# Loads behind the last router step: rows and weights by turns, and register loads without bounds

## The chip, the cores and the metric

The kernel runs on one core of a Trainium2 chip. The metric is the device time of one execution in microseconds (us); the smaller the better. Engines are named as the profile names them: PE is TensorE, DVE is VectorE, ACT is ScalarE, POOL is GpSimd, SP is SyncE, which only issues DMAs here.

## What is computed

The reference is one block of a vision transformer on 8 sequences of 512 tokens and one class token each, 128 channels wide. Attention over two 64-channel halves of the input makes the tokens, a class token is put in front, then

```python
h = _L0_tok_ref(x, ...)                         # four small attentions per sequence
h = jnp.concatenate([cls_tok, h], axis=1)
h = h + _L0_attn_ref(_layernorm(h), Wq, Wk, rel_content_bias)   # 8 heads, sigmoid weights
h = h + _L0_ffn_ref(_layernorm(h), Wr, br, W1, b1, W2, b2)      # 8 experts, top 2
```

and in the last step, with `xf` the 4104 tokens:

```python
vals, idx = jax.lax.top_k(softmax(xf @ Wr + br), 2)
cw = (one_hot(idx, 8) * vals[..., None]).sum(axis=1)
out = sum over e of cw[:, e] * (relu(xf @ W1[e] + b1[e]) @ W2[e] + b2[e])
```

## The kernel before

The attention goes sequence by sequence. Behind the attention of each sequence a router (`ROUTE`, steps `mix` to `pos`) picks two experts for each token, and POOL scatters each token's normalised row twice into a DRAM tensor `Xs`, into the places of its two experts (L575). The expert work then runs over 72 tiles of 128 rows: tiles 0 to 48 are full tiles that become known while later sequences are still in the router, tiles 49 to 55 are the last, partly filled tiles of experts 0 to 6, tile 56 that of expert 7, and tiles 57 to 71 are the remaining full tiles. The number of full tiles that are known after each sequence is `STAGES`, and `PARTIAL` is 49. `schd` is the last step of the tile table that DVE works out behind each router (`scha` to `schd`, L883 to L914).

One expert tile `i` takes these steps. SP loads its 128 rows from `Xs` into one of `RBUF` = 8 buffers `fr` (step `ldr`, `tile_rows`, L466 and L467) and its expert's weights, 578 KB, from a DRAM copy `fwd` into one of `FBUF` = 6 ring buffers `fw` (step `ldw`, `tile_weights`, L479 and L481). PE transposes the rows (step `ft`, L1272) and DVE copies them to `fx` (L1062). PE multiplies by W1 (step `fu`, L1280), ACT makes `hs` of it (L707), PE multiplies by W2 (step `fy`, L1285), DVE adds the bias and weighs the rows (`ys`, L1069 and L1071), and POOL scatters them to a DRAM tensor `Z` (L612). PE's steps are interleaved: `fu` of a tile, then `fy` of the tile ahead of it, then `ft` of the next but one.

Which tile and which expert a load is for is only known on the chip. So SP reads an address from the tile table `sched` into a register (`value_load`, L466 and L479), and the DMA uses it. With `min_val` and `max_val` given, instructions that bound and assert the value stand behind the load.

Two waits on SP matter. A row load of tile `i` waits until the scatter of tile `i - 8` has landed (`sc_done`), since that scatter reads its row buffer. A weight load waits until DVE has read the result of the `fy` that used its ring buffer last. SP works through its list in order, so whatever stands behind a waiting load waits too.

Before the partly filled tiles can be loaded, the places behind each expert's last row must be blank: `blanks` writes 128 blank rows for each of the 8 experts, with an address from a register each (L487 and L488). It stands ahead of the last `schd`, and the row load of tile 49 waits for all of it (L464) and, by the `schd` ahead of it, for the last router scatter (L504). The weights of tiles 49 to 55 don't go through the ring: `kept_weights` loads experts 0 to 6 into the free tile `qk` as soon as the attention is done with it, and PE's `fu` of these tiles reads them from there (`W<-fx,qk` in the trace).

The order of all engines is one list, `PLAN`. `plan` weaves streams of steps by planned times (`SPANS`) and step lengths (`LENGTH`, `LONG`), and `with_loads` puts `ldr` and `ldw` between the steps: before, it loads rows up to 8 tiles and ring weights up to 6 tiles beyond the number `done` of `fy` steps. Behind the last `fy` the 8 sequences are read back from `Z`, summed on DVE and written out.

Of the kernel before, what the change touches and what calls it, by code (L numbers as in the profile page):

```python
# [8 lines left out]
B, L, C = 8, 512, 64  # L9
# [5 lines left out]
EX, F = 8, 512  # L15
# [31 lines left out]
FBUF, RBUF, YBUF = 6, 8, 4  # L47
# [80 lines left out]
LENGTH = {'k': 2.5, 'q': 2.0, 'v': 3.6, 'max': 0.25, 'neg': 2.5, 'shift': 5.5, 'rcp': 0.33, 'exp': 2.32, 'av': 0.73, 'ot':  # L128
          0.0, 'norm': 3.0, 'ln1': 5.0, 'xT': 3.0, 'xp': 3.06, 'tk': 0.82, 'tq': 0.82, 'qp': 0.59, 'kp': 1.05, 'tanh': 1.08,
          'use': 8.0, 'at': 0.94, 'mix': 1.66, 'mid': 1.28, 'lnb': 5.6, 'yT': 2.55, 'logits': 2.72, 'topa': 1.96, 'topb':  # L130
          2.18, 'topc': 6.2, 'topd': 5.02, 'rank': 1.1, 'pos': 2.54, 'scha': 0.19, 'schb': 1.0, 'schc': 1.92, 'schd': 0.92,
          'cls': 11.78, 'clp': 1.4, 'setup': 3.15, 'ft': 2.69, 'fu': 2.07, 'fy': 1.9}
LONG = {('v', 1): 4.0, ('max', 7): 3.6, ('av', 0): 0.0, ('av', 2): 0.48, ('av', 4): 0.0, ('av', 6): 0.0, ('av', 7): 3.0,
        ('tanh', 2): 0.0, ('tanh', 4): 0.0, ('tanh', 8): 0.0, ('tanh', 10): 0.1, ('tanh', 12): 0.0, ('tanh', 14): 0.0,
        ('kp', 1): 3.4, ('v', 2): 6.32, ('v', 7): 1.36, ('exp', 0): 3.3, ('exp', 2): 0.86, ('tanh', 1): 6.0, ('qp', 4): 0.2,
        ('qp', 1): 0.26, ('kp', 7): 14.62, ('v', 6): 3.46, ('kp', 6): 3.52, ('qp', 6): 6.08, ('kp', 5): 4.22, ('tanh', 0):
        0.0, ('tanh', 3): 0.2, ('tanh', 5): 0.0, ('tanh', 6): 0.28, ('tanh', 7): 0.0, ('tanh', 9): 0.0, ('tanh', 11): 0.0,
        ('tanh', 13): 0.0, ('tanh', 15): 0.0, ('use', 6): 3.5, ('av', 14): 5.9, ('av', 5): 0.8, ('max', 15): 2.15, ('qp',
        15): 5.1, ('exp', 15): 2.2, ('v', 10): 0.0}
SPANS = {'first': (-0.695, -0.22), 'setup': (-0.512, -0.064), 'proj': (-0.034, 0.518), 'heads': (0.205, 1.029), 'tokens':  # L140
# [110 lines left out]


def weights_at(i):
    return i if i < PARTIAL else i - EX + 1
# [40 lines left out]
def build(nc, A):  # L295
    with ExitStack() as ctx:
# [3 lines left out]
        def sem(name):  # L300
            return ctx.enter_context(nc.semaphore(name))
# [74 lines left out]
        qh, ql, kh, kl = (qk[:, k, :, :] for k in range(4))  # L376
        S, S0 = AC, Y
# [29 lines left out]
        beyond_ready, fk_in = sem("beyond_ready"), sem("fk_in")  # L407
# [5 lines left out]
        def weights_of(i):  # L413
            return fk[:, i - PARTIAL, :] if kept(i) else fw[:, weights_at(i) % FBUF, :]
# [30 lines left out]
        def _(sp):  # L445
# [12 lines left out]
            def tile_rows(i):  # L458

                k = i % RBUF  # L460
                if i >= RBUF:
                    sp.wait_ge(sc_done[k], 16 * (i // RBUF))
                if i == PARTIAL:
                    sp.wait_ge(blank_done, 16 * EX)  # L464
                at = NT + (NFULL + i - PARTIAL if PARTIAL <= i < PARTIAL + EX else full_at(i))
                row = sp.value_load(sched[0:1, at:at + 1], min_val=0, max_val=DUMMY)  # L466
                sp.dma_start(fr[:, k, :], Xs[bass.ds(row, TILE), :]).then_inc(fr_in[k], 16)  # L467

            def tile_weights(i):

                r = weights_at(i)
                k = r % FBUF
                if r >= FBUF:
                    before = r - FBUF
                    wait_read(sp, ("fy", before if before < PARTIAL else before + EX - 1, B))
# [5 lines left out]
                sp.dma_start(fw[:, k, :], src).then_inc(fw_in[k], 16)  # L481
# [604 lines left out]
        def _(pe):  # L1086
# [58 lines left out]
            for s in PLAN:  # L1145
# [192 lines left out]
```

## Time and profile before

| | us |
|---|---|
| median of 3 runs | 761.44 |
| lowest and highest | 761.05 and 762.59 |
| the profiled execution's own time | 762.46 |
| its span, first to last instruction | 760.5 |

The span and what lies around it make the profiled time: 762.46 - 760.5 = 1.96 us. The profile of it gives busy times by engine, the chain of work that ended last, followed back from the last instruction, waits, and the instructions in order of time. All times below are us from the span's start. The part at stake lies between 650 and 740 us: until 662 the last routed tokens, then the blanks and the table, from 677 tiles 49 to 71, and from 737 the reading back and the sums.

### The profile page before, as it was taken

To read this page: it belongs to the slowest core of one execution; us is meant where nothing else is said; L and a number is where in the kernel's file an instruction comes from. 1 tells how busy PE (TensorE), PEld (TensorE's weight loads), DVE (VectorE), ACT (ScalarE), POOL (GpSimd) and SP (SyncE) were. 2 spreads that over 40 slices of the span, in tenths; PEclk is the share of its full clock that TensorE was granted. 3 is DMA by queue.
4 is the path that set the end of the run, shared out by engine and by line. 5 is a ranking of instruction groups with operands and counts; after the bars stand their busy time and mean duration, and the time that the engine had idled before them with its cause. 6 is when DMAs were issued, how large, how long until landed. Compare 5 with 4: busy or idle time off the path is not lost.

```text
span 760.5 us, 12658 instructions
## 1 busy us (share of the span) xinstructions
PE 646.8 (85%) x3950; PEld 410.3 (54%) x3950; DVE 386.1 (51%) x1187; ACT 447.8 (59%) x907; POOL 169.4 (22%) x202
## 2 busy tenths in 40 slices
PE   5888898798879879997999889988999997778760
PEld 2464435443634455365546654664558666778750
DVE  5446406832683476257535763476337634723225
ACT  4526864866487468656775577557756663434430
POOL 1000001013004000421042104220423453544330
PEclk8578799699979988998899879996999999979995
DMA  9400000000000701221122212221224559846948
GB/s 252 113 1 15 0 1 1 15 6 24 14 1 29 216 14 36 71 77 53 39 68 81 86 39 63 77 81 36 64 65 137 164 168 345 268 126 197 291 130 324
DMA packets 35759, 72.02 MB, mean 95 GB/s; under 512 B 7092, under 2 KB 18910, under 8 KB 35696
## 3 DMA queue, kind: packets, MB, share of 16 engines
q1 hardware_dynamic: 29680, 60.05, 26.1%
q0 software_dynamic: 4416, 8.48, 3.2%
q10 hardware_dynamic: 1600, 2.70, 1.0%
q8 instruction: 33, 0.54, 0.3%
q14 instruction: 30, 0.25, 0.1%
HBM read 60.03 MB, written 16.42 MB: 101 GB/s over the span
## 4 chain that ended last, share of the span: by engine, by line
PE 66%; ACT 11%; issue 8%; DVE 7%; DMA 3%; POOL 3%; SPq 1%; POOLq 0%; ACTq 0%; DVEq 0%
PE W L1220 12%; PE W L1280 9%; ACT W L644 8%; PE W L1285 8%; PE AC L1232 7%; PE Y L1242 6%; PE W L1141 3%; PE W L1143 2%; PE W L1142 2%; PE W L1191 2%; POOL Xs L575 2%; PE W L1159 2%; PE W L1168 2%; PE W L1163 2%; DVE nm L942 2%
## 5 line engine op out<-in xcount | busy, mean ns | idle before, releaser
L652 ACT ACTIVATE te<-W 128x1024 f32<-128x1024 f32 x128 | 125.6, 1029 | 36.6 <-PE W L1220 36.4
L1220 PE MATMUL W<-qk 64*128 64x512 f32 x768 | 119.0, 439 | 8.7 <-issue 5.3
L612 POOL DMA_INDIRECT Z<-ys,fr x72 | 72.3, 1004 | 239.3 <-DVE ys L1071 226.0
L707 ACT ACTIVATE hs<-W,fw 128x128 f32<-128x128 f32 x260 | 74.4, 370 | 74.6 <-PE W L1280 74.5
L1220 PEld LDWEIGHTS W<-qk 64*128 64x128 f32 x768 | 73.1, 199 | 47.5 <-issue 21.1
L644 ACT ACTIVATE W<-W,nm 128x512 f32<-128x512 f32 x128 | 85.2, 687 | 9.8 <-DVE nm L942 9.8
L1280 PE MATMUL W<-fx,fw 128*128 128x128 f32 x520 | 75.4, 290 | 16.8 <-issue 9.9
L575 POOL DMA_INDIRECT Xs<-rows,posu x64 | 61.7, 964 | 117.4 <-DVE posu L782 100.1
L1280 PEld LDWEIGHTS W<-fx,fw 128*128 128x128 f32 x520 | 67.3, 200 | 34.5 <-issue 30.2
L638 ACT ACTIVATE xe<-W 128x1024 f32<-128x1024 f32 x64 | 63.8, 1026 | 33.8 <-PE W L1191 33.8
L942 DVE TENSOR_REDUCE nm<-W 128x2 f32<-128x1024 f32 x64 | 76.8, 1222 | 7.9 <-PE W L1177 5.0
L1069 DVE TENSOR_TENSOR ys<-W,fw 128x128 f32<-128x128 f32 x65 | 18.8, 290 | 114.8 <-PE W L1285 110.5
L1285 PE MATMUL W<-fw,hs 128*128 128x128 f32 x520 | 71.9, 282 | 1.0 <-ACT hs L707 1.0
L1285 PEld LDWEIGHTS W<-fw,hs 128*128 128x128 f32 x520 | 65.1, 195 | 13.7 <-issue 12.9
L1232 PE MATMUL AC<-te,vz 128*32 128x512 f32 x512 | 70.8, 626 | 2.0 <-ACT AT L663 2.0
L1177 PE MATMUL W<-kz,qs 32*128 32x512 f32 x128 | 40.3, 664 | 36.5 <-ACT W L644 35.2
L1242 PE MATMUL Y<-xe,v 128*64 128x512 f32 x256 | 66.5, 631 | 0.3 <-ACT xe L638 0.2
L545 POOL TENSOR_TENSOR sm<-sm,con 128x4 f32<-128x4 f32 x16 | 16.6, 1039 | 163.7 <-DVE sm L737 152.6
L1177 PEld LDWEIGHTS W<-kz,qs 32*128 32x128 f32 x128 | 16.8, 243 | 57.0 <-ACT W L644 52.4
L1005 DVE SCALAR_TENSOR_TENSOR qk<-W,bias,qk 128x512 fp32r<-128x512 f32 x32 | 23.9, 748 | 23.4 <-ACT qk L692 23.2
L1242 PEld LDWEIGHTS Y<-xe,v 128*64 128x64 f32 x256 | 14.9, 139 | 34.3 <-issue 19.9
L969 DVE TENSOR_TENSOR x<-W,den 128x256 f32<-128x256 f32 x16 | 6.7, 421 | 51.6 <-PE W L1197 36.3
(237 smaller groups left out, 960.7 us busy)
## 6 DMA issues: line engine op xcount, KB each, us to landing
fw<-fwd SPq DMA_DIRECT2D x65, 578.0 KB, 4.5
fr<-Xs SPq DMA_DIRECT2D x72, 65.0 KB, 2.5
fwd<-in_w SPq DMA_DIRECT2D x2, 2048.0 KB, 15.2
qk<-Z SPq DMA_DIRECT2D x8, 512.0 KB, 6.7
qk<-fwd SPq DMA_DIRECT2D x7, 578.0 KB, 8.9
xin<-in_xT SPq DMA_DIRECT2D x8, 256.0 KB, 2.7
out<-te ACTq DMA_DIRECT2D x8, 256.0 KB, 4.2
Z<-ys,fr POOLq DMA_INDIRECT x72, 3.8
```

The costliest lines, as they stand in the source:

```text
L575: g.indirect_dma_start(Xs, bass.IndirectOffsetOnAxis(ap=posu[:, k, t:t + 1], axis=0), rows[:, k, t, :], None).then_inc(xs_done[n], 16)
L612: g.indirect_dma_start(Z, bass.IndirectOffsetOnAxis(ap=fr[:, i % RBUF, P:P + 1].bitcast(U32), axis=0), ys[:, i % YBUF, :], None, bounds_ch ...
L638: a.activation(xe[:, at:at + 2, :], W[:, slot(s):slot(s) + 2, :], ACT.Exp).then_inc(w_read[slot(s)], 1)
L644: ins = a.activation(W[:, slot(s, r), :], W[:, slot(s, r), :], ACT.Exp, bias=nm[:, t, c0:c0 + 1], accum_out=den[:, t, k, r:r + 1])
L652: a.activation(te[:, at:at + 2, :], W[:, slot(s):slot(s) + 2, :], ACT.Tanh, scale=0.5 * float(DK) ** -0.5).then_inc(w_read[slot(s)], 1)
L707: ins = a.activation(hs[:, i % 2, f, :], W[:, slot(s), tile(f)], ACT.Relu, bias=weights_of(i)[:, FW_B1 + f:FW_B1 + f + 1])
L942: v.tensor_reduce(nm[:, t, c0:c0 + ROWS + 1:ROWS], W[:, slot(s):slot(s) + 2, :], AX_X, ALU.max, negate=True).then_inc(max_ready, 1)
L1220: ins = mm(W[:, slot(s, r), :], kp[head, j, tile(t)], qp[head, j, :], start=part == 0, stop=part == 2)
L1232: ins = mm(AC[band, :], vz[:, n % 2, t, H // HALVES * k + j, :], te[:, (4 * group + j) % TRING, :], start=t == 0, stop=t == LT - 1)
L1242: ins = mm(Y[r * C:(r + 1) * C, :], v1[:, t * ATT + 2 * k + r, :], xe[:, (2 * pair + r) % XRING, :], start=t == 0, stop=t == LT - 1)
L1280: ins = mm(w[:, tile(f)], weights_of(i)[:, f * P:(f + 1) * P], fx[:, i % 2, :], start=True, stop=True)
L1285: ins = mm(w[:, 0:D], hs[:, i % 2, f, :], weights_of(i)[:, FW_W2 + f * P:FW_W2 + (f + 1) * P], start=f == 0, stop=f == FB - 1)
```

## The change

`with_loads` places the loads behind the last `schd` in another way, and all `value_load`s lose their bounds. Some numbers of the plan's table change, too, and a third home for weights (`spare`) is written in but has `SPARE` = 0 tiles, so nothing uses it.

```diff
-        while rows < min(known, done + RBUF) or weights < min(known, NT if kept(weights) else done + FBUF):
-            if weights < min(known, NT if kept(weights) else done + FBUF) and weights <= rows:
-                out += [("ldw", weights, B)] * (not kept(weights))
-                weights += 1
-            else:
-                out.append(("ldr", rows, B))
-                rows += 1
+        if s[0] in ("schd", "fy"):
+            ahead = 0
+            while True:
+                more_rows = rows < min(known, done + RBUF)
+                more_weights = weights < known and done >= weights_free(weights) and ahead < (2 if s[0] == "fy" else FBUF)
+                if more_weights and (weights < rows or not more_rows):
+                    out += [("ldw", weights, B)] * (not kept(weights))
+                    ahead += not kept(weights)
+                    weights += 1
+                elif more_rows:
+                    out.append(("ldr", rows, B))
+                    rows += 1
+                else:
+                    break
...
+def weights_free(i):
+
+    if kept(i) or spare(i) or RING_TILES.index(i) < FBUF:
+        return 0
+    return RING_TILES[RING_TILES.index(i) - FBUF] + 1
...
-                row = sp.value_load(sched[0:1, at:at + 1], min_val=0, max_val=DUMMY)
+                row = sp.value_load(sched[0:1, at:at + 1])
...
-                    ex = sp.value_load(sched[0:1, full_at(i):full_at(i) + 1], min_val=0, max_val=EX - 1)
+                    ex = sp.value_load(sched[0:1, full_at(i):full_at(i) + 1])
...
-                    row = sp.value_load(beyond[0:1, ex:ex + 1], min_val=0, max_val=DUMMY - TILE)
+                    row = sp.value_load(beyond[0:1, ex:ex + 1])
...
-          2.18, 'topc': 6.2, 'topd': 5.02, 'rank': 1.1, 'pos': 2.54, 'scha': 0.19, 'schb': 1.0, 'schc': 1.92, 'schd': 0.92,
+          2.18, 'topc': 6.2, 'topd': 5.02, 'rank': 1.1, 'pos': 2.54, 'scha': 0.19, 'schb': 1.0, 'schc': 1.92, 'schd': 0.58,
```

`weights_free(i)` is the number of tiles that must be done before the ring has a free buffer for tile `i`: the tile that used it six ring tiles earlier, plus one. Between tiles 49 and 55 no ring weights are used, so the ring's six buffers come free with tiles 43 to 48.

On SP, behind the last router step. Before, the loads begin with nine row loads (tiles 49 to 57) in a row. Here is the last of them (L466 and L467), the weight load of tile 56 (L481 alone, its expert is fixed), then tiles 58 and 57:

```order
L466 TENSOR_LOAD sched
L466 ISA x2
L467 ISA
L467 DMA fr<-Xs 128x130
L481 DMA fw<-fwd 128x1156
L466 TENSOR_LOAD sched
L466 ISA x2
L467 ISA
L467 DMA fr<-Xs 128x130
L479 TENSOR_LOAD sched
L479 ISA x2
L481 ISA
```

Now the same lines are L489, L490, L502 and L505, the two ISA rows behind each register load are gone, and the weight load of tile 56 stands behind the third row load (tile 51), then the rows of tile 52, the weights of 57 and the rows of 53:

```order
L489 TENSOR_LOAD sched
L490 ISA
L490 DMA fr<-Xs 128x130
L505 DMA fw<-fwd 128x1156
L489 TENSOR_LOAD sched
L490 ISA
L490 DMA fr<-Xs 128x130
L502 TENSOR_LOAD sched
L505 ISA
L505 DMA fw<-fwd 128x1156
L489 TENSOR_LOAD sched
L490 ISA
```

The turns go on up to the weights of tile 61 and the rows of tile 57. Behind them come the rows of tiles 58 to 63 without weights, and from the weights of tile 62 on the list is that of before. Ahead of the last `schd` nothing moves on SP but the first six pairs of all, where rows now stand ahead of weights.

On DVE, at the last tile table. Before, its last six operations (L909 to L914) come first, and then the `fy` of tile 43 (L1069 and L1071) and the copy of tile 46 (L1062):

```order
L907 TENSOR_TENSOR sd<-sd,con 1x15
L909 TENSOR_SCALAR sd<-sd 1x15
L910 SCALAR_TENSOR_TENSOR sd<-sd 1x15
L911 TENSOR_TENSOR sd<-sd 1x8
L912 TENSOR_TENSOR sd<-sd 1x8
L913 TENSOR_SCALAR sched<-sd 1x15
L914 TENSOR_SCALAR sched<-sd 1x15
L1069 TENSOR_TENSOR ys<-W,fw 128x128
L1071 TENSOR_SCALAR ys<-ys,fr 128x128
L1062 COPY fx<-W 128x128
```

Now tile 43 (L1093 and L1095) stands ahead of them:

```order
L931 TENSOR_TENSOR sd<-sd,con 1x15
L1093 TENSOR_TENSOR ys<-W,fw 128x128
L1095 TENSOR_SCALAR ys<-ys,fr 128x128
L933 TENSOR_SCALAR sd<-sd 1x15
L934 SCALAR_TENSOR_TENSOR sd<-sd 1x15
L935 TENSOR_TENSOR sd<-sd 1x8
L936 TENSOR_TENSOR sd<-sd 1x8
L937 TENSOR_SCALAR sched<-sd 1x15
L938 TENSOR_SCALAR sched<-sd 1x15
L1086 COPY fx<-W 128x128
```

In the same way the copy of tile 45 now stands ahead of the table's first operation (`scha`). Elsewhere the new numbers swap single neighbouring steps: 38 of the list's 950 places hold another step than before.

## Rows read from the trace of the kernel before

**Rows 1.** The chain that ended last, 655 to 680 us: start, us, what
```profile
659.47 0.28 SPq L466
659.77 0.15 SPq L466
...
660.04 0.04 SPq L467
...
671.67 2.68 DMA Xs<-blank
```

**Rows 2.** PE in order of time, tiles 49 to 71: start, us, what, [idle before, releaser]
```profile
677.16 0.45 PE L1272 MATMUL W<-con,fr 128*128 128x128 f32 x1 [4.59 <-DMA fr<-Xs]
677.40 1.93 PE L1285 MATMUL W<-fw,hs 128*128 128x128 f32 x8
...
693.19 1.06 PE L1280 MATMUL W<-fx,fw 128*128 128x128 f32 x8
...
718.03 1.06 PE L1285 MATMUL W<-fw,hs 128*128 128x128 f32 x8
...
720.95 1.13 PE L1280 MATMUL W<-fx,fw 128*128 128x128 f32 x8 [1.75 <-issue]
...
732.28 1.13 PE L1280 MATMUL W<-fx,fw 128*128 128x128 f32 x8 [0.38 <-issue]
```

**Rows 3.** SP's DMA issues (tiles 49 to 57, weights of 57), then the latter's issue to landing
```profile
675.16 13.67 SPq L467 DMA_DIRECT2D fr<-Xs  x9
...
691.25 0.34 SPq L481 DMA_DIRECT2D fw<-fwd  x1
...
DMA to landing us min/median/max: 4.6/4.6/4.6
```

**Rows 4.** By stretches: us, PE PEld DVE ACT POOL busy, PEclk, DMA share, GB/s
```profile
696.00:720.00 24.00, 18.93 (x153) 17.23 (x153) 6.99 (x27) 10.30 (x36) 8.74 (x9) 1.00 0.93 283
```

**Rows 5.** Issue to landing on quiet DMA engines: L467, L612 (676 to 688 us), L481 (688.9)
```profile
DMA to landing us min/median/max: 1.8/1.9/2.4
...
DMA to landing us min/median/max: 2.1/2.3/2.3
...
DMA to landing us min/median/max: 4.1/4.1/4.1
```

**Rows 6.** SP's instructions at L466 and L467, 600 to 761 us: ns min/median/max
```profile
L466 SPq FUSED_REGOPS  x37: 152/152/159, 606.0 to 723.6; - x37
...
L467 SPq FUSED_REGOPS  x37: 37/42/42, 606.2 to 723.9; - x37
```

**Rows 7.** SP's waits, 671 to 676 us: us in total, times, longest
```profile
SPq L464 <- DMA Xs<-blank: 1.5, 1, 1.5
SPq L504 <- DMA Xs<-rows,posu: 0.5, 1, 0.5
```

**Rows 8.** DMA queues and issues, 688 to 733 us
```profile
q1 hardware_dynamic: 4464, 10.47, 76.8%
q0 software_dynamic: 586, 0.95, 5.7%
...
fw<-fwd SPq DMA_DIRECT2D x16, 578.0 KB, 5.0
fr<-Xs SPq DMA_DIRECT2D x15, 65.0 KB, 3.7
```

**Rows 9.** Issue to landing, 694 to 722 us (L467, L612), then L467, 600 to 761 us
```profile
DMA to landing us min/median/max: 2.4/3.8/5.5
...
DMA to landing us min/median/max: 4.1/4.7/4.9
...
DMA to landing us min/median/max: 1.8/3.2/8.3
```

**Rows 10.** POOL's scatters of tiles 49 and 55 in order of time
```profile
685.49 0.98 POOL L612 DMA_INDIRECT Z<-ys,fr  x1 [3.77 <-issue]
...
696.56 0.97 POOL L612 DMA_INDIRECT Z<-ys,fr  x1 [0.93 <-DVE ys L1071]
```

More of the change, by code:

```diff
@@ L46 @@
 FW = FW_B2 + D
-FBUF, RBUF, YBUF = 6, 8, 4
+FBUF, RBUF, YBUF, SPARE = 6, 8, 4, 0
 C_ID, C_SEL, C_HALF, C_IOTA = 0, P, 3 * P, 4 * P
@@ L127 @@
 CLASS = parse("cls0 clp0 cls1 cls2 clp2 cls3 clp3 cls4 cls5 clp5 cls6")
[L128 removed]
+LENGTH = {'k': 2.5, 'q': 2.0, 'v': 3.6, 'max': 0.25, 'neg': 2.5, 'shift': 5.5, 'rcp': 0.33, 'exp': 2.32, 'av': 0.3, 'ot':
           0.0, 'norm': 3.0, 'ln1': 5.0, 'xT': 3.0, 'xp': 3.06, 'tk': 0.82, 'tq': 0.82, 'qp': 0.59, 'kp': 1.05, 'tanh': 1.08,
[L130 to L132 removed]
+          'use': 7.6, 'at': 0.94, 'mix': 1.66, 'mid': 1.28, 'lnb': 5.6, 'yT': 2.55, 'logits': 2.72, 'topa': 1.96, 'topb':
+          2.18, 'topc': 6.2, 'topd': 5.02, 'rank': 1.1, 'pos': 2.54, 'scha': 0.19, 'schb': 1.0, 'schc': 1.92, 'schd': 0.58,
+          'cls': 11.78, 'clp': 1.88, 'setup': 3.15, 'ft': 2.69, 'fu': 2.07, 'fy': 1.9}
@@ L138 @@
+        ('qp', 1): 0.26, ('kp', 7): 20.47, ('v', 6): 1.73, ('kp', 6): 3.52, ('qp', 6): 12.16, ('kp', 5): 4.86, ('tanh', 0):
+        0.0, ('tanh', 3): 0.2, ('tanh', 5): 0.0, ('tanh', 6): 0.61, ('tanh', 7): 0.0, ('tanh', 9): 0.0, ('tanh', 11): 0.0,
         ('tanh', 13): 0.0, ('tanh', 15): 0.0, ('use', 6): 3.5, ('av', 14): 5.9, ('av', 5): 0.8, ('max', 15): 2.15, ('qp',
         15): 5.1, ('exp', 15): 2.2, ('v', 10): 0.0}
-SPANS = {'first': (-0.695, -0.22), 'setup': (-0.512, -0.064), 'proj': (-0.034, 0.518), 'heads': (0.205, 1.029), 'tokens':
+SPANS = {'first': (-0.695, -0.22), 'setup': (-0.513, -0.064), 'proj': (-0.034, 0.518), 'heads': (0.205, 1.029), 'tokens':
@@ L250, in kept, with spare @@
     return PARTIAL <= i < PARTIAL + EX - 1
-def weights_at(i):
-    return i if i < PARTIAL else i - EX + 1
+def spare(i):
+    return PARTIAL + EX - 1 + FBUF <= i < PARTIAL + EX - 1 + FBUF + SPARE
+RING_TILES = [i for i in range(NT) if not kept(i) and not spare(i)]
+def weights_free(i):
+    if kept(i) or spare(i) or RING_TILES.index(i) < FBUF:
+        return 0
+    return RING_TILES[RING_TILES.index(i) - FBUF] + 1
 def full_at(i):
@@ L376, in build @@
         qh, ql, kh, kl = (qk[:, k, :, :] for k in range(4))
+        fs = [room[:].rearrange("p k l -> p (k l)")[:, k * FW:(k + 1) * FW] for room in (xe, te) for k in range(SPARE // 2)]
         S, S0 = AC, Y
@@ L406, in build @@
         sc_done = [sem(f"sc_done{i}") for i in range(RBUF)]
-        beyond_ready, fk_in = sem("beyond_ready"), sem("fk_in")
+        beyond_ready, fk_in, fs_in = sem("beyond_ready"), sem("fk_in"), sem("fs_in")
         ys_ready, out_done = sem("ys_ready"), [sem(f"out_done{k}") for k in range(OUTS)]
@@ L413, in weights_of @@
         def weights_of(i):
-            return fk[:, i - PARTIAL, :] if kept(i) else fw[:, weights_at(i) % FBUF, :]
+            if kept(i):
+                return fk[:, i - PARTIAL, :]
+            if spare(i):
+                return fs[i - PARTIAL - EX + 1 - FBUF]
+            return fw[:, RING_TILES.index(i) % FBUF, :]
         def wait(eng, s, k):
@@ L465, in tile_rows @@
                 at = NT + (NFULL + i - PARTIAL if PARTIAL <= i < PARTIAL + EX else full_at(i))
-                row = sp.value_load(sched[0:1, at:at + 1], min_val=0, max_val=DUMMY)
+                row = sp.value_load(sched[0:1, at:at + 1])
                 sp.dma_start(fr[:, k, :], Xs[bass.ds(row, TILE), :]).then_inc(fr_in[k], 16)
             def tile_weights(i):
[L471 to L475, printed above, removed]
+                if spare(i):
+                    wait(sp, xe_used, 2 * LT * B)
+                    wait(sp, te_used, LT * HALVES * B)
+                elif weights_free(i):
+                    wait_read(sp, ("fy", weights_free(i) - 1, B))
                 if i == PARTIAL + EX - 1:
@@ L478, in tile_weights @@
                 else:
-                    ex = sp.value_load(sched[0:1, full_at(i):full_at(i) + 1], min_val=0, max_val=EX - 1)
+                    ex = sp.value_load(sched[0:1, full_at(i):full_at(i) + 1])
                     src = fwd[bass.ds(ex, 1), :, :].rearrange("a p c -> p (a c)")
-                sp.dma_start(fw[:, k, :], src).then_inc(fw_in[k], 16)
+                ready = fs_in if spare(i) else fw_in[RING_TILES.index(i) % FBUF]
+                sp.dma_start(weights_of(i), src).then_inc(ready, 16)
             def blanks():
@@ L1275, in _ @@
                         pe.wait_ge(fk_in, 16 * (EX - 1))
-                    else:
-                        wait(pe, fw_in[weights_at(i) % FBUF], 16 * (weights_at(i) // FBUF + 1))
+                    elif spare(i):
+                        pe.wait_ge(fs_in, 16 * SPARE)
+                    else:
+                        r = RING_TILES.index(i)
+                        wait(pe, fw_in[r % FBUF], 16 * (r // FBUF + 1))
                     wait_read(pe, ("ft", i, B))
```

4 lines of the change are left out of this document (1 added, 3 removed).

## The prediction, made before the change had run

> **What bounds the kernel now.** The page's share of SP in the chain that ended last is small, but it is an average over the whole kernel, and most of that lies where this change does nothing. So the first view is that chain in order of time, around 655 to 680 us. There it is SP's list: it runs without a break from 659.47, the row load of tile 48, over two weight loads and the eight blank writes to the last blank's issue at 671.67. That blank lands 2.68 us later, and tile 49's row load, with its own register load, only issues at 675.16 [rows 1, 3]. PE sits idle for 4.59 us until then [rows 2]. This is the first place.
>
> The second is PE in order of time behind it. Where nothing is late a tile takes 1.90 us, which is how the six tiles up to tile 56 run. From the `fu` of tile 56 at 693.19 to that of tile 71 at 732.28 PE takes 39.09 us for 15 tiles [rows 2], against 28.5 at 1.90: 10.6 us too many. The gaps are put down to "issue", which says only that the profile names no releaser. The weights' landings name it: tile 57's are issued at 691.25 and land 4.6 us later at 695.85 [rows 3], and its `fu` starts at 695.98, behind a gap. The same holds for ten of the 14 tiles behind it, and the largest gap is 1.75 us, at tile 66 [rows 2]. The DMA engines are 93% busy from 696 to 720 [rows 4]. From 676 to 688, in contrast, they carry row loads that land in 1.9 us [rows 5], and tile 56's weights issue only behind nine row loads that take from 675.16 to 688.83 [rows 3], though their ring buffer has been free since tile 43. The transfers are bunched late while the engines that carry them rest early.
>
> **Part 1, shorter register loads.** Between the end of the register load (659.75) and L467's address arithmetic (660.04) lie the two instructions that go: 0.29 us with their gaps, some 0.27 of it saved [rows 1]. But the first of them takes 152 ns where the same kind takes 37 ns at L467 [rows 6], so up to 0.115 us may be waiting for the register's value, and this wait moves to the next instruction. A load saves 0.155 to 0.27 us. I take 0.155, since the same operation needs so little elsewhere. On the chain to the last blank stand 11 such loads (tile 48's rows, two weights, eight blanks): 11 x 0.155 = 1.7 us. What is late next? The last router scatter: SP waits 0.5 us for it at L504, then 1.5 us at L464 for the blanks [rows 7]. It landed at about 672.65, and nothing here moves it, so the blanks can give at most 1.55 us. With 0.155 of tile 49's own load the start of tile 49 comes 1.7 us earlier (at most 1.8, with the long saving). The two DVE operations now ahead of the table's end cost it 0.6 us; the table was finished at 664.1, 8 us before SP asks for it, so they cost nothing. The copy ahead of `scha` delays `beyond` by 0.2 us, to 660.4, against SP's blanks at 662.0: nothing. The single swaps elsewhere are priced at 0, with 0.5 us to either side.
>
> The Trainium skill, DMA: Bandwidth & Descriptors, section "Latency and other measured facts", gives a `tensor_load` a floor of about 600 ns. By that rule the removed instructions would stand in the shadow of the load, part 1 would give next to nothing, and the time would be that of rival (b), 757.0. The trace speaks against it: the instruction that needs the value is done 0.45 us after the load's start. The case has a rival below all the same, priced from rows.
>
> **Part 2, weights 56 to 61 early.** I keep the times of before (tile 49 at 677.16) and subtract part 1 at the end. SP starts an item about every 1.10 us, now 0.95. The rows of tiles 50 and 51 issue at 676.1 and 677.1, the weights of 56 at 677.5, then by turns rows 52 at 678.5, weights 57 at 679.4, and so on to weights 61 at 687.0.
>
> What do these transfers cost the DMA engines? From 688 to 733 us, SP's queue took 76.8% of 45 us for 16 weights and 15 rows, or 2.2 us for a pair, and POOL's 5.7%, or 0.14 us for each of 19 scatters [rows 8]: 2.3 us a tile, and about 2.0 without rows, by the bytes. The six early weights are thus done at about 691, and none of tiles 56 to 61 waits for its weights.
>
> Are the rows late, now that weights stand between them? With one weight load ahead and a small backlog a row needs 3.8 to 5.1 us instead of 1.9, and 2.4 to 5.5 is what rows show among weights [rows 9]. Tile 52 (issue 678.5) is there at 682.5 and needed at 683.6; tile 55 at 689 and needed at 689.3; tile 56 at 691 for 691.2; tile 57 must first wait for tile 49's scatter (POOL at 685.49 [rows 10]) and lands at 692 to 693.4 for 693.1. I price this at +0.5 us.
>
> The Trainium skill, same page, section "Queues, rings and completion order", says that on each DMA engine descriptors are consumed in ring order. This rule speaks against the change: small row loads queue behind 578 KB. The trace agrees (1.9 us alone, 3.8 in the median among weights), and the sum above has it.
>
> Then tile 62. Its weights stand behind tile 63's rows, which wait for tile 55's scatter. POOL starts that at 696.56 [rows 10]; on quiet engines it lands in 2.3 us [rows 5], at 698.9; two items later, at 700.4, the weights issue, and land in the 4.1 us of a first weight load [rows 5]: 704.5. PE wants them at 693.19 + 6 x 1.90 = 704.6. No gap yet. From there on ten weights are bunched again, as before. Two limits hold: at 93% busy, the DMA engines give a tile each 2.3 / 0.93 = 2.5 us for seven steps and 2.15 for the last two, so `fu` of 71 at 704.6 + 17.5 + 4.3 = 726.4. And the loop over the scatter, row buffer and SP's list, from `fy` of tile 64 to `fu` of tile 71, took 732.28 - 718.03 = 14.25 us [rows 2]. At the new pace `fy` of 64 starts at 713.1, so 713.1 + 14.25 - 0.3 (two shorter items) = 727.1. The loop ends last. Saved: 732.28 - 727.1 = 5.2 us. Bounds: 4.2, if each step takes the 2.6 us that tiles 57 to 71 took (36.3 us in 14 steps), and 7.4, if the engines never rest (704.6 + 7 x 2.3 + 2 x 2.0 = 724.8).
>
> **The sum**, against the profiled execution: 762.46 - 1.7 - 5.2 + 0.5 = 756.1. The execution is 1.0 above the median of 761.44, so the median becomes **755.0**. Behind `fu` of 71 nothing changes (28.2 us to the end).
>
> **Rivals.** (a) *The shortage only moves.* The gaps grow with the bunching, and if the bunch of 62 to 71 grows them as that of 57 to 66 did, tile 71 will be as late as tile 66 was: 720.95 - 693.19 - 19.0 = 8.8 us instead of 10.6 [rows 2]. Saved 1.8: 761.4 - 1.7 - 1.8 + 0.5 = 758.4. For it speaks that the list from 62 on is unchanged; against it, that the row loads end with tile 71 and the engines are quiet when it starts.
>
> (b) *The items don't get shorter.* Then part 1 is 0 and the loop 0.3 longer: 761.4 - 4.9 + 0.5 = 757.0.
>
> (c) *The engines run full*, with no late rows: 761.4 - 1.8 - 7.4 = 752.2, or less if the granted clock isn't halved behind the shorter idle. PE's eight matmuls at 677.40 took 1.93 us, against 1.06 later [rows 2], a halved clock behind the 4.59 us of idle; that costs about 2.5 us up to 682.5.
>
> (d) *Slower: rows starve.* If tile 49's scatter takes 4.9 us and tile 57's row load the longest 8.3 [rows 9], the rows land at 685.49 + 4.9 + 0.6 + 8.3 = 699.3 instead of 693.1: 6.2 us, and an idle PE gets the halved clock again, 2.5 us. 761.4 - 1.7 - 5.2 + 6.2 + 2.5 = 763.2. It decides from about 5 us of waiting on, when the clock falls too. The 8.3 was seen while seven kept weight loads were queued in one go; here at most one or two are ahead.
>
> **How the numbers follow.** Forecast 755.0 (753.5 to 756.5): 0.42. (a) 0.20, (b) 0.12, (c) 0.16, (d) 0.05, and 0.05 for rows that starve by some 4 to 6 us and eat the gain. A measurement can tell about 0.2% (1.5 us) from no change. Faster is the forecast with (a), (b) and (c): 0.90; same 0.05; slower 0.05. The range for 8 in 10 leaves out (d), the even case and the outer parts of (a) and (c): 751.5 to 759.5.
>
> **What would show it.** Right: 0.80 to 0.95 us between SP's back-to-back DMA issues; tile 49's transpose some 1.7 us earlier and L504 as the longer of the two waits ahead of it; weight issues from about 676 on, DMA share over 0.8 there; no "issue" gaps in `fu` of tiles 57 to 61, and gaps again from tiles 63 or 64. Wrong: PE waiting for `fr` in tiles 52 to 57 by over 1 us, gaps from tile 62 as large as those of 57 were, or the last router scatter landing later than 672.6 since blanks and it now overlap.

## The result and the profile after

The changed kernel takes 757.36 us in the median (755.97 to 759.47, 8 runs), the kernel before 762.56 us in the runs of the same comparison (761.05 to 764.46, 8 runs). The ratio is 0.994, its 95% interval 0.9924 to 0.9956: 5.2 us faster, beyond the 0.2% that count as no change. The forecast of 755.0 was a gain of 6.4 us on a median of 761.44. The changed kernel ran once more with the experiments (`r_after`): 0.9956 (0.9938 to 0.9974), 4.1 us.

The profiled execution after took 758.81 us with a span of 756.8, 3.7 us less than the span before. Three instructions cut both spans into parts: the transpose of tile 20, ahead of all that the load list changes noticeably, that of tile 49, and the `fu` of tile 71. PE in order of time, the transpose of tile 20 of the kernel before:

```profile
528.25 0.27 PE L1272 MATMUL W<-con,fr 128*128 128x128 f32 x1
```

and of the changed kernel the transposes of tiles 20 and 49, then the `fu` of tiles 56, 57, 62 to 66, 70 and 71 (in brackets the idle time ahead and what ended it; [rows 2] are those of before):

```profile
529.94 0.27 PE L1296 MATMUL W<-con,fr 128*128 128x128 f32 x1
...
678.80 0.45 PE L1296 MATMUL W<-con,fr 128*128 128x128 f32 x1 [4.66 <-DMA fr<-Xs]
...
694.84 1.11 PE L1307 MATMUL W<-fx,fw 128*128 128x128 f32 x8
696.79 1.06 PE L1307 MATMUL W<-fx,fw 128*128 128x128 f32 x8
...
706.27 1.06 PE L1307 MATMUL W<-fx,fw 128*128 128x128 f32 x8
708.22 1.13 PE L1307 MATMUL W<-fx,fw 128*128 128x128 f32 x8
711.51 1.13 PE L1307 MATMUL W<-fx,fw 128*128 128x128 f32 x8 [1.16 <-issue]
714.11 1.13 PE L1307 MATMUL W<-fx,fw 128*128 128x128 f32 x8 [0.47 <-issue]
717.09 1.13 PE L1307 MATMUL W<-fx,fw 128*128 128x128 f32 x8 [0.84 <-issue]
...
726.70 1.13 PE L1307 MATMUL W<-fx,fw 128*128 128x128 f32 x8 [0.81 <-issue]
728.56 1.06 PE L1307 MATMUL W<-fx,fw 128*128 128x128 f32 x8
```

Up to tile 20 the changed kernel's execution is 1.69 us late. That doesn't belong to the change: the second profile of the same kernel (`r_after`) has tile 20 at 528.08. From tile 20 to tile 49 both take the same, 148.91 us before and 148.86 after. From there to the `fu` of tile 71 it was 55.12 us, and is 49.76: 5.36 us saved. Up to tile 63 no tile waits for weights or rows; the gaps begin at tile 64. Behind tile 71 nothing changed (28.2 us to the end).

SP's DMA issues show both parts of the change at work: start, us, what.

```profile
663.79 7.05 SPq L512 DMA_DIRECT2D Xs<-blank  x8
...
678.82 0.42 SPq L505 DMA_DIRECT2D fw<-fwd  x1
679.72 0.33 SPq L490 DMA_DIRECT2D fr<-Xs  x1
680.53 0.33 SPq L505 DMA_DIRECT2D fw<-fwd  x1
681.36 0.33 SPq L490 DMA_DIRECT2D fr<-Xs  x1
...
692.68 8.96 SPq L490 DMA_DIRECT2D fr<-Xs  x7
702.12 0.33 SPq L505 DMA_DIRECT2D fw<-fwd  x1
```

An item of SP's list (register load, address arithmetic, DMA issue) now takes 0.82 us (679.72 to 681.36 are two) where it took about 1.10, and the weights of 56 issue at 678.82, not at 688.8. But the first part bought nothing. The chain that ended last now has this row, and SP's waits, 668 to 678 us, are these (us in total, times, longest):

```profile
670.51 5.72 DMA Xs<-blank
```
```profile
SPq L528 <- DMA Xs<-rows,posu: 4.6, 1, 4.6
SPq L487 <- DMA Xs<-blank: 0.5, 1, 0.5
```

The last blank issued at 671.67 before, 11.48 us behind the row load of tile 48, and landed in 2.68 us [rows 1]. Now it issues 9.29 us behind that load, 2.2 us sooner, and lands in 5.72. SP waits 4.6 us for the last router scatter instead of 0.5 [rows 7]; counted from tile 20 that scatter lands 1.2 us later than before. What was won at the issue is lost by the landing. The busy share of the DMA engines by stretches, before and then after (us, busy of PE, PEld, DVE, ACT and POOL, granted clock, DMA share, GB/s):

```profile
656.00:672.00 16.00, 12.61 (x97) 12.19 (x97) 8.88 (x44) 5.95 (x21) 11.65 (x13) 0.89 0.86 242
```
```profile
656.00:672.00 16.00, 12.43 (x96) 12.13 (x95) 9.73 (x47) 5.96 (x22) 11.31 (x12) 0.89 0.96 265
...
692.00:704.00 12.00, 12.00 (x109) 11.97 (x109) 4.67 (x18) 7.21 (x26) 5.82 (x6) 1.00 0.34 89
704.00:712.00 8.00, 6.84 (x60) 6.53 (x60) 3.11 (x12) 4.19 (x15) 4.21 (x5) 1.00 0.91 273
712.00:720.00 8.00, 6.68 (x58) 6.27 (x57) 2.33 (x9) 3.42 (x12) 2.57 (x3) 1.00 0.99 348
```

The engines are as good as full ahead of tile 49, rest from 692 to 704, and are full again in the second bunch of weights.

### The profile page after: what moved, and what is told of

Read it like the earlier page. It is cut to its first block, busy times and chain, and to the rows that moved or that the text cites. A ratio compares the mean times of both kernels' runs of the same rounds, so it can differ in the third digit from the quotient of the medians.

```text
span 756.8 us, 12372 instructions
## 1 busy us (share of the span) xinstructions
PE 646.2 (85%) x3950; PEld 410.8 (54%) x3950; DVE 386.2 (51%) x1187; ACT 447.0 (59%) x907; POOL 169.2 (22%) x202
## 4 chain that ended last, share of the span: by engine, by line
PE 65%; ACT 11%; issue 8%; DVE 8%; DMA 5%; POOL 3%; SPq 1%; ACTq 0%; POOLq 0%; DVEq 0%
PE W L1244 11%; ACT W L668 8%; PE W L1307 8%; PE W L1312 7%; PE AC L1256 7%; PE Y L1266 6%; PE W L1165 3%; POOL Xs L599 3%; PE W L1167 2%; PE W L1166 2%; PE W L1215 2%; PE W L1192 2%; PE W L1187 2%; PE W L1183 2%; DVE nm L966 2%
## 5 line engine op out<-in xcount | busy, mean ns | idle before, releaser
L1093 DVE TENSOR_TENSOR ys<-W,fw 128x128 f32<-128x128 f32 x65 | 18.8, 290 | 111.3 <-PE W L1312 106.1
L1266 PEld LDWEIGHTS Y<-xe,v 128*64 128x64 f32 x256 | 14.6, 138 | 33.7 <-issue 19.2
```

The lines of the kernel that those rows point to most:

```text
L1266: ins = mm(Y[r * C:(r + 1) * C, :], v1[:, t * ATT + 2 * k + r, :], xe[:, (2 * pair + r) % XRING, :], start=t == 0, stop=t == LT - 1)
```

## The experiments

For each kernel the table gives the ratio to the kernel before in the same batch, with its 95% interval, and from the one profile the two stretches: T20 to T49 between the transposes of tiles 20 and 49, and T49 to `fu` 71. Bounds means bounds in the register loads.

| kernel | ratio | interval | T20 to T49 | T49 to fu 71 |
|---|---|---|---|---|
| before | 1 | | 148.91 | 55.12 |
| after | 0.9940 | 0.9924 to 0.9956 | 148.86 | 49.76 |
| r_after | 0.9956 | 0.9938 to 0.9974 | 148.04 | 50.74 |
| e1_no_bounds | 0.9972 | 0.9953 to 0.9991 | 148.90 | 53.45 |
| e2_turns | 0.9982 | 0.9956 to 1.0009 | 148.64 | 53.11 |
| e3_blank_bounds | 0.9951 | 0.9931 to 0.9970 | 148.34 | 50.15 |
| e7_old_tables | 0.9948 | 0.9923 to 0.9973 | 149.05 | 50.76 |
| e6_thin | 0.9907 | 0.9875 to 0.9940 | 145.80 | 50.63 |
| e4_lag | 0.9908 | 0.9877 to 0.9939 | 147.96 | 47.99 |
| e8_spare4 | 0.9973 | 0.9951 to 0.9996 | 148.60 | 52.06 |
| e9_gap | 0.9908 | 0.9883 to 0.9934 | 148.43 | 49.64 |
| e10_gap_lag | 0.9918 | 0.9893 to 0.9943 | 148.36 | 47.78 |
| e11_early | 0.9888 | 0.9864 to 0.9913 | 144.35 | 47.90 |
| e12_early_lag | 0.9865 | 0.9838 to 0.9893 | 145.35 | 47.34 |

The four profiles of the changed kernel and its two near relatives (after, r_after, e3, e7) spread by 1.0 us in either stretch, so a single profile tells nothing below that. The repeat also shows how much of the first profile was chance: tile 49 stands 17.6 us behind tile 48's row load in the one profile of the changed kernel, 16.7 in the other, and 17.0 in the kernel before.

### The two parts apart

`e1_no_bounds` is the kernel before with this edit in the three register loads:

```diff
-                row = sp.value_load(sched[0:1, at:at + 1], min_val=0, max_val=DUMMY)
+                row = sp.value_load(sched[0:1, at:at + 1])
```

> The kernel before with one edit: the three register loads of SP's addresses carry no bounds. Order, tables and load list are those of before. Both theories expect an SP item of 0.82 us instead of 1.10 us, since the profile after showed 0.82 between its back-to-back issues. Theory A (the denser blanks slow the last router scatter): that scatter lands over 7 us after its start on POOL (before 5.8), tile 49's first transpose stands within 0.5 us of 17.7 us behind tile 48's row load, as before, and the kernel gains only the gap in fu at 646 us (0.7) and some tenths in the tail's loop: -0.5 to -1.5 us. Rival B (the scatter was late in the profile after by the new operation order or by chance, and the shorter items pay in full): it lands 5.8 us after its start, tile 49 starts 16.0 to 16.2 us behind tile 48's row load, and the kernel gains 1.7 + 0.7 + 0.5 = 2.9 us.

The gain is 2.0 us, between the two. The profile speaks for A on the stretch ahead of tile 49, which is as long as before (148.90). The last router scatter starts on POOL at 667.8 and SP's wait for it is 3.6 us:

```profile
SPq L504 <- DMA Xs<-rows,posu: 3.6, 1, 3.6
SPq L464 <- DMA Xs<-blank: 0.6, 1, 0.6
```

But in the tail the shorter items alone gave 1.7 us in this one profile, not some tenths. The weights of 56 issue 11.3 us behind T49 (689.30 - 678.03), where they did so 11.7 us behind it before, and every later pair in the loop over scatter, row load and weight load costs 0.55 us less of SP's list.

`e2_turns` is the kernel before with the new loop in `with_loads`, and with bounds and old tables.

> The kernel before with one edit: the new load list (weights and rows by turns, weights 56 to 61 early). Bounds and all tables of before stay, so an SP item takes 1.10 us. Theory A (the early weights alone carry the tail's gain, limited by the DMA engines): from tile 49's first transpose to the fu of tile 71 49.8 to 50.8 us (before 55.12, after 49.76), nothing gained ahead of tile 49, the kernel 4.3 to 5.3 us faster. Rival B (the shorter items are a condition of it: with 1.10 us an item, rows between weights come late): gaps in fu at tiles 52 to 57, the stretch takes over 51.5 us, and the kernel gains under 3.6 us.

Here A falls and B stands: 1.5 us faster with an interval that reaches no change, and 53.11 us in the tail, 2.0 saved instead of 4.8. SP's issues and PE's transposes of tiles 53, 54 and 55 show why:

```profile
678.36 0.34 SPq L484 DMA_DIRECT2D fr<-Xs  x1
679.47 0.34 SPq L498 DMA_DIRECT2D fw<-fwd  x1
680.58 0.34 SPq L484 DMA_DIRECT2D fr<-Xs  x1
681.69 0.34 SPq L498 DMA_DIRECT2D fw<-fwd  x1
```
```profile
684.76 0.30 PE L1289 MATMUL W<-con,fr 128*128 128x128 f32 x1 [0.15 <-DMA fr<-Xs]
687.23 0.30 PE L1289 MATMUL W<-con,fr 128*128 128x128 f32 x1 [0.32 <-DMA fr<-Xs]
689.63 0.30 PE L1289 MATMUL W<-con,fr 128*128 128x128 f32 x1 [0.25 <-DMA fr<-Xs]
```

A row load and a weight load by turns are two items of 1.11 us. That makes 2.22 us per tile, and PE wants one every 1.90 us. So the steps up to tile 57 take 1.8 us more in all than at 0.82 us an item, and the weights of 62 come later with them: these issue 25.4 us behind T49, against 23.3 in the changed kernel. Two items of 0.82 are 1.64 us, below the 1.90, and there no row is late. Whether the two parts give more together than apart isn't shown: the tail gained 1.7 and 2.0 us alone and 4.8 together, which is 1.1 us more than their sum and about what single profiles scatter, and the times of the same batch are 2.0 and 1.5 us alone and 4.1 together.

`e7_old_tables` is the changed kernel with the tables of durations of before.

> The changed kernel with the planner's tables of durations of before, so that PE, DVE and ACT run in the order of before (the copy of tile 46's transpose ahead of the end of the router's table again) and only the load list and the register loads are changed. Theory A (the single swaps cost and give nothing): same time as the changed kernel within 1 us, tile 49 16.5 to 17.7 us behind tile 48's row load. Rival B (the swapped DVE operations cost the second tile-49 term its gain): 0.6 to 1.5 us faster than the changed kernel. Rival C (the swaps earlier in the kernel carry part of the gain): over 1 us slower.

A: its ratio of 0.9948 lies between those of the two measurements of the changed kernel. The swaps of single steps are worth nothing that can be seen.

### What holds tile 49 back

`e3_blank_bounds` is the changed kernel with the blanks' bounds put back:

```diff
-                    row = sp.value_load(beyond[0:1, ex:ex + 1])
+                    row = sp.value_load(beyond[0:1, ex:ex + 1], min_val=0, max_val=DUMMY - TILE)
```

> The changed kernel with the bounds put back on the eight blank writes alone, so that these issue every 1.10 us and not every 0.82. Theory A (density of blanks slows the last router scatter): it lands 5.8 to 6.3 us after its start on POOL instead of 7.35; the last blank lands 2.2 us later than in the changed kernel, and becomes what SP waits for last; tile 49 starts within 0.5 us of where it does in the changed kernel; time the same within 0.7 us. Rival B (the scatter's landing doesn't depend on it): it lands at 7.3 again, and the blanks' 2.2 us are hidden but for about 1 us of wait: same time within 0.5 us. What tells them apart is the landing, not the time. Rival C (blanks are on the path in spite of the profile): 2.2 us slower.

A, and C is out: the time is the changed kernel's in the same batch (0.9951 and 0.9956), and tile 49 stands where it did (148.34). The last router scatter lands at 672.02, 5.5 us behind its start on POOL (A had 5.8 to 6.3), and SP waits longest for the blanks:

```profile
SPq L487 <- DMA Xs<-blank: 1.8, 1, 1.8
SPq L528 <- DMA Xs<-rows,posu: 0.6, 1, 0.6
```

The last blank shows it best. Its issue is given behind the row load of tile 48, its landing behind its issue, in us:

| | item of a blank on SP | last blank's issue | its landing |
|---|---|---|---|
| before, e2, e3 | 1.10 | 11.5, 11.2, 13.2 | 2.7, 3.3, 3.0 |
| e1, after, r_after, e7 | 0.82 | 9.8, 9.3, 8.9, 9.4 | 4.8, 5.7, 5.1, 5.2 |

The 13.2 of `e3` is long because its row load of tile 48 stood 2 us earlier than in the others. What is issued 2 us sooner lands 2 us more slowly. The scatters themselves scatter more: the last one took 5.5 to 6.2 us in the first three kernels and 6.2 to 7.4 in the four others. The runs so far tell that density matters to the landings, not whether the queued amount is the cause.

So the next kernel takes transfers away and leaves the density of SP's items alone. `e6_thin` is the changed kernel with this; the weights of tiles 47 and 48 are loaded in part only:

```diff
-                sp.dma_start(weights_of(i), src).then_inc(ready, 16)
+                if i in (PARTIAL - 2, PARTIAL - 1):
+                    sp.dma_start(weights_of(i)[:, 0:P], src[:, 0:P]).then_inc(ready, 16)
+                else:
+                    sp.dma_start(weights_of(i), src).then_inc(ready, 16)
```

> The changed kernel with the loads of the weights of tiles 47 and 48 cut to 128 of 1156 columns: the rest of these two tiles' weights isn't loaded. They take SP's items as before, but 0.5 instead of 4 us of the DMA engines. Theory A (what holds tile 49 back is the amount of transfers that stand queued from 656 to 672 us, so that the last router scatter and the last blank land when the engines have worked them off, however densely SP issues): tile 49's first transpose comes 14 to 15.3 us behind tile 48's row load instead of 16.7 to 17.6, the last router scatter lands under 5.5 us after its start on POOL instead of 6.2 to 7.4; kernel 2 to 3.5 us faster than the changed one. Rival B (SP's chain of issues and the fixed latency of a DMA set it): the landings stay at 6 to 7 us, tile 49 at 16.5 or later, gain under 1 us.

A in the profile's numbers, and more than A in the time. Tile 49 comes 14.3 us behind the row load of tile 48, and 145.80 us behind tile 20, 2.2 to 3.3 us less than in the changed kernel and its relatives; the last blank, issued at 9.4 us, lands in 2.5. Issue to landing of the eight router scatters, first in the changed kernel and then here:

```profile
DMA to landing us min/median/max: 4.6/5.8/7.4
```
```profile
DMA to landing us min/median/max: 2.9/3.5/4.4
```

and the DMA share is down to 0.43 and 0.31 (here 662 to 670 us; the changed kernel's execution is 3.8 us later at tile 20, and has 0.95 and 0.83 in its 665.8 to 673.8):

```profile
662.00:666.00 4.00, 2.53 (x12) 2.56 (x13) 1.68 (x11) 0.38 (x2) 2.87 (x3) 0.60 0.43 125
666.00:670.00 4.00, 4.00 (x22) 4.00 (x22) 0.78 (x3) 1.51 (x6) 3.01 (x4) 0.55 0.31 99
```

The kernel is 3.5 to 4.5 us faster than the changed one, expected were 2 to 3.5. SP's row load of tile 48 and POOL's last router scatter start where they did (131.5 and 138.7 us behind tile 20, in the changed kernel 131.3 and 138.2), so nothing upstream moved, only the landings. The start of tile 49 is thus held by the amount that stands queued on the DMA engines from 656 to 672 us: weights 44 to 48, the rows, the router scatters and the blanks. When SP issues them sooner they land no sooner.

### The second bunch of weights

`e4_lag` changes the list behind tile 55 by one tile:

```diff
-                more_rows = rows < min(known, done + RBUF)
+                more_rows = rows < min(known, done + RBUF - (done > PARTIAL + EX - 2))
```

> The changed kernel with one edit in the load list: from the fy of tile 55 on the rows are loaded seven tiles ahead, not eight, so that the weights of tile 62 stand ahead of the rows of tile 63, and so on to the end. Rows 63 wait for the scatter of tile 55; weights 62 only need the fy of tile 56. In the profiles of the changed kernel weights 62 issue 23.3 us behind tile 49's first transpose, behind that wait. Theory A (the second bunch, weights 62 to 71, sets the end of the tail, and it starts when weights 62 issue): they issue at 20 to 21 us, the gaps begin no earlier, and the fu of tile 71 comes 2 to 3 us earlier than in the changed kernel (49.8 to 50.7), at 47 to 48.5; kernel 1.5 to 3 us faster than the changed one. Rival B (the loop over scatter, row buffer and SP's list sets the end): rows issued one item later make up for it, fu of 71 at 49.5 or later, no gain or a loss of up to 1 us.

A. The weights of 62 issue at T49 + 21.9 (697.75 - 675.87), a little later than expected and 1.4 us sooner than in the changed kernel; the `fu` of 71 stands at T49 + 47.99, the ratio is 0.9908. PE's waits show that the limit has changed, first in the changed kernel (676 to 730 us), then here (674 to 725):

```profile
PE W L1296 <- DMA fr<-Xs: 4.7, 1, 4.7
PE W L1307 <- issue: 4.0, 5, 1.2
```
```profile
PE W L1296 <- DMA fr<-Xs: 6.0, 5, 3.8
```

No `fu` waits for weights any more. The four further waits, 2.2 us, are transposes that wait for rows.

`e8_spare4` sets `SPARE` to 4, so that the weights of 62 to 65 issue right behind those of 61.

> The changed kernel with its constant SPARE at 4: weights 62 to 65 go to rooms that are free by then, so that they issue right behind weights 61, into the stretch from 692 to 704 us where the DMA engines are 34% busy. Theory A (idle DMA time there is the reserve): the engines stay over 0.9 busy from T0+4 to T0+22 (T0 is tile 49's first transpose), no gap in fu at tiles 62 to 66, fu of tile 71 at T0+46 to T0+48 instead of 49.8 to 50.7, kernel 2 to 4 us faster than the changed one. Rival B (rows starve: two weight loads between two row loads are 4 us of transfers for one tile of 1.9 us): transposes of tiles 57 to 61 wait for rows by over 2 us in all, and the gain is under 1 us or a loss of up to 3 us.

B, with a loss of 1.4 to 2.5 us on the two measurements of the changed kernel. These are the transpose of tile 57, the `fu` of 56 and the `fy` of 55:

```profile
695.35 0.30 PE L1296 MATMUL W<-con,fr 128*128 128x128 f32 x1 [2.26 <-DMA fr<-Xs]
695.49 1.93 PE L1307 MATMUL W<-fx,fw 128*128 128x128 f32 x8
697.20 1.91 PE L1312 MATMUL W<-qk,hs 128*128 128x128 f32 x8
```

Two weight loads between two row loads are queued ahead of the rows. The DMA engines are 87% busy from 688 to 700 us, so the idle time is used, but the rows, which PE needs first, land later: 4.4 us in the median from 676 to 700, against 1.9 in the changed kernel, where most rows in that time stand among no weights. The tail pays twice: 2.5 us until the row is there, and another 1.9 in the next step, since behind the idle time the eight matmuls take 1.93 us instead of 1.06, at a halved clock (the mean granted clock is 0.60 from 695 to 698 us).

`e9_gap` holds these four weights back by an entry in `weights_free`, so that one stands behind each of the rows 59 to 62:

```diff
+    if spare(i):
+        return i - 10
```

> The changed kernel with SPARE at 4 and the weights of tiles 62 to 65 held back in the load list until tiles 52 to 55 are through, so that one weight load stands behind each of the row loads 59 to 62, and never two between rows before them. In the run with SPARE 4 alone PE waited for the rows of tiles 57 and 58 (steps of 4.4 and 3.8 us instead of 1.90). Theory A (DMA time from 692 to 704 us is the reserve, and only the crowding of rows spoilt it): tiles 50 to 57 at 1.90 a tile as in the changed kernel, no gap over 0.5 us before tile 66, and the fu of tile 71 at T0+44.6 to T0+46.5 (T0 is tile 49's first transpose; changed kernel 49.8 to 50.8, list with rows seven ahead 48.0); kernel 3.5 to 5.5 us faster than the changed one. Rival B (rows behind weights starve whenever the engines are full): gaps of over 2 us in all before row buffers of tiles 59 to 64, fu of 71 at T0+48 or later.

The time is 0.9908, some 3 us better than the changed kernel, but the profile has B's numbers: a step of 3.8 us at tile 61, and T49 + 49.64, inside the range of the changed kernel. The DMA share from 692 to 704 rises from 0.34 to 0.84, and what it buys is a different place for the waits. Of the 3.7 us between the two profiled executions 2.9 lie ahead of tile 20, where the kernels are alike. So where the median's 3 us come from stays open.

`e10_gap_lag` is the same with rows seven ahead.

> The kernel e9_gap with rows seven tiles ahead from tile 55 on, as in e4_lag, so that the weights of 66 issue before the rows of 63. If weights are early enough by the spare rooms, there is nothing for it to gain: fu of tile 71 within 0.5 us of e9_gap. If the last bunch (66 to 71) still sets the end, 0.5 to 1.5 us earlier than e9_gap.

The `fu` of 71 comes 1.9 us sooner than in `e9_gap`, the time isn't better (0.9918, the intervals overlap). Beside `e4_lag` the spare rooms give nothing: 47.78 and 47.99. Behind tile 49 the limit is now the rows' own loop, not the weights.

### Both ends

`e11_early` uses the four spare rooms twice, for the weights of 44 to 47 and then of 62 to 65. The ring runs four tiles ahead by that. Its list also allows only one weight load behind each `fy` from tile 50 on, where it was two. The main lines:

```diff
+EARLY, LATE = PARTIAL - 1 - SPARE, PARTIAL + EX - 1 + FBUF
...
-    return PARTIAL + EX - 1 + FBUF <= i < PARTIAL + EX - 1 + FBUF + SPARE
+    return EARLY <= i < EARLY + SPARE or LATE <= i < LATE + SPARE
```

> The kernel e9_gap with the four spare rooms also used for the weights of tiles 44 to 47 before, and the ring thereby four tiles ahead: their loads issue from about 646 to 656 us instead of 654 to 663, into the 4 us from 651 to 655 in which the engines were 27 to 50% busy. Theory A (the amount of transfers queued from 655 to 672 us sets the start of tile 49; 2.5 us of engine time are moved out of it): tile 49's first transpose 1 to 2.3 us earlier against a fixed point early in the kernel (the transpose of tile 20), 147 to 146 us behind it instead of 148.0 to 149.1; kernel 1 to 2 us faster than e9_gap. Rival B (what remains is the chain of router, scatters and latency): within 0.5 us of 148.5, same time as e9_gap. Rival C (rows 45 to 48 behind weights come late): slower by 1 us or more, with PE waiting for rows before tile 48.

A, and by more than expected: T20 to T49 is 144.35, 3.7 to 4.7 us less than in the changed kernel and its relatives. Windows of this kernel, then its transpose of tile 49 and the eight matmuls behind it:

```profile
646.00:658.00 12.00, 10.95 (x96) 10.54 (x96) 8.10 (x43) 5.95 (x21) 5.28 (x6) 1.00 0.93 319
658.00:666.00 8.00, 4.48 (x40) 4.27 (x39) 6.70 (x32) 2.29 (x8) 6.18 (x7) 1.00 1.00 313
```
```profile
673.49 0.30 PE L1304 MATMUL W<-con,fr 128*128 128x128 f32 x1 [1.09 <-DMA fr<-Xs]
673.63 1.12 PE L1320 MATMUL W<-fw,hs 128*128 128x128 f32 x8
```

From 652 to 656 us the changed kernel has the DMA engines 42% busy; here they never rest from 646 to 666, and are done by then. The idle time of PE is 1.09 us and the clock isn't halved behind it (1.12 us for the eight matmuls, 1.93 behind the 4.59 us of idle before [rows 2]). Not all of the 3.7 to 4.7 us is the DMA engines': POOL starts the last router scatter 137.4 us behind tile 20 here, 138.2 and 138.7 in the two profiles of the changed kernel; it lands in 4.3 us where it took 6.2 to 7.4. Against `e9_gap` the tail is 1.7 us shorter as well, in one profile each; the edit to the list and the earlier start aren't told apart there. The time gained is smaller than the profile's: 9.4 us on the kernel before, where the two stretches have 11.8.

`e12_early_lag` adds the list of `e4_lag`.

> The kernel e11_early (spare rooms used twice, ring four tiles ahead) together with the list of e4_lag (from tile 55 on rows seven tiles ahead, so that weights issue before a row that has to wait for its scatter). If the two gains have separate causes they add: tile 49's first transpose 144 to 145 us behind that of tile 20, as in e11_early (before 148.9), and the fu of tile 71 at T0+45.5 to T0+47 (e11_early 47.9; e10_gap_lag against e9_gap gave 1.9); kernel 0.985 to 0.988 of the kernel before. If what is left of the tail belongs to the row loads alone, which wait for scatters and now stand behind earlier weights, fu of 71 stays at T0+47.5 to 48.5 and the ratio at 0.988 to 0.990.

0.9865 (0.9838 to 0.9893), 752.04 us against 762.95, 10.9 us less: the best of all, though its interval overlaps that of `e11_early`. Tile 49 stands 145.35 us behind tile 20, with POOL's last router scatter at 138.4 and again 4.3 us to land, so 2.7 to 3.7 us is the surer figure for what the moved weights give. The tail of 47.34 lies between the two expectations and 0.6 us below `e11_early`, within what profiles scatter: the two gains in the tail don't add.

## Why the prediction was right, and where it was not

**The sign and the place.** The sum gave 6.4 us and 5.2 were measured. Nearly all of the gain comes from the tail, by the early weights. The weights of 62 were to issue 23.2 us behind T49 (700.4 against 677.16) and did so 23.3 us behind; no tile up to 63 waits; behind that the DMA engines are full again and the steps cost 2.64 us ((726.70 - 708.22) / 7, put at 2.5). Saved were to be 5.2 us; the one profile of the changed kernel gives 5.36, the four of it and its relatives 4.8 in the mean. Rival (a), that the shortage only moves, is out for this kernel: the 15 tiles from 56 to 71 now take 33.7 us instead of 39.1 (694.84 to 728.56), where it would have left 37.3. Rival (c) needed DMA engines that never rest behind tile 62, at 2.3 us a tile; it was 2.64.

**The last limit of the tail** was named on a weak ground. The forecast took the loop over scatter, row buffer and SP's list, from `fy` of tile 64 to `fu` of tile 71, as a fixed length of 14.25 - 0.3 us, and so let it end last. It is no fixed length: 13.48 us in the changed kernel (715.08 to 728.56) and 12.17 in `e4_lag` (711.69 to 723.86), which only issues weights ahead of rows that wait. In the changed kernel PE waits at `fu`s, and the weights they need stand in SP's list behind row loads that wait for scatters, so the two limits aren't apart there. That T49 + 49.9 was forecast and 49.8 to 50.8 measured is good luck to that extent.

**Part 1 failed at one sentence:** "It landed at about 672.65, and nothing here moves it". The step took SP's chain as what sets the last blank's landing, and the landing times as constants behind the issue. The forecast's own list of signs had it: the last router scatter lands later than before, and tile 49 doesn't come 1.7 us earlier. The trace of before showed the engines 86% busy in that stretch, 93% from 664 to 668, and wasn't read there. Instead of 1.7 us the eight profiles without bounds and with whole weights in the same order up to tile 49 (after, `r_after`, `e1`, `e4` and `e7` to `e10`) show T20 to T49 of 148.5 in the mean, against 148.8 in the two with bounds: 0.3 us. `e6_thin` and `e11_early` show what moves the start of tile 49: transfers taken out of the stretch.

**The size of an item was wrong in the other direction.** I took 0.155 us for two removed instructions, with 0.27 as the upper end; it was 0.28 to 0.29, the whole of it, so no wait for the register's value moved to the next instruction. On the chain ahead of tile 49 that was worth next to nothing. In the tail it was worth more than the 0.3 us given for it: the forecast had 0.95 us an item, thus 1.90 a pair, just PE's own pace, and rival (b) had 4.9 us for part 2 with the old items. `e2_turns`, which is that case, saved 2.0 us in the tail and 1.5 in time. The forecast never asked whether the load list works without the shorter items.

**Rows behind weights** were priced at +0.5 us, and none waits up to tile 62. This term was 0, but by little. Those issued between the weights, 679 to 686 us, land far more slowly than the 1.9 us of rows by themselves:

```profile
DMA to landing us min/median/max: 3.9/4.9/6.0
```

The 6.0 is that of tile 55, issued at 684.61 and thus there at 690.6, 0.3 us ahead of its transpose at 690.93; the forecast had 3.8 to 5.1 us. The price was real for a denser list (`e8_spare4`), and the clock fell there too: rival (d) as it was described, with more weights in front of a row than this change puts there.

**The sum.** With 0.3 and 4.8 instead of 1.7, 5.2 and -0.5, it comes to 5.1 us, and measured are 5.2 and 4.1. The measured median of 757.36 lies in the wide range, but outside the 753.5 to 756.5 that the forecast itself was given. Rival (b) had the time almost exactly (757.0), by luck: items did get shorter, and the kernel in which they don't, `e2_turns`, is 3 us slower than that.

The Trainium skill, DMA: Bandwidth & Descriptors, section "Latency and other measured facts", puts a `tensor_load` at no less than about 600 ns. This trace doesn't agree: the load takes 0.27 us on SP in the median, and the two instructions behind it cost their full time.

## What to carry to other kernels

Before an issuing queue is made faster, look at the DMA share of the stretch it issues into: here, with 0.86 to 0.96, the last landing didn't follow the issue, and taking transfers out of the stretch did help (`e6_thin`, `e11_early`). A list that loads two things by turns holds its pace only if the two items together take less than a tile; here 1.64 against 1.90 us worked, and at 2.22 the rows fell behind. And weights could be put ahead of a row that has to wait anyway (`e4_lag`), while two of them between rows that don't wait cost more than they gave (`e8_spare4`).

## What the runs showed of the hardware

- Reading an address into a register, shaping it and issuing the DMA takes SP 0.82 us. Bounds on the value add 0.28 us.
- Nearly the same bytes can take different shares of the DMA engines' time. Over 19 us, from 4.0 us ahead of the row load of tile 48, the two queues together have 74.5% for 4.00 MB before and 81.7% for 4.04 MB after. How densely SP issues doesn't explain it: `e2_turns` with items of 1.11 us has 81.8% for 4.03 MB, `e1_no_bounds` with 0.82 us has 76.0% for 3.94 MB. The cause stays open. The queues before and in `e2_turns`:

```profile
q1 hardware_dynamic: 2104, 3.06, 59.1%
q0 software_dynamic: 457, 0.94, 15.4%
```
```profile
q1 hardware_dynamic: 2091, 3.10, 64.8%
q0 software_dynamic: 448, 0.93, 17.0%
```

- The length from start to tile 20 varies between executions by 3.8 us (526.16 to 529.94 in the profiles of kernels that differ little there, and 1.86 us between two profiles of one kernel). Stretches between two fixed instructions compare better than spans.
